# Starting the first half of the tokens ahead of the second half in a small transformer tower

## What was changed

The images are laid out in two halves of three pieces (`x0` with the weights, 576 KB a piece; `x1`, 512 KB a piece), and the first pack of constants is fetched between them. The first half of the tokens is embedded, normalised and sent through the feed-forward, queries, keys and values while the second half is still in an earlier stage. The root of the second half's normalisation goes to GpSimd (as a power of minus one half). The scores of the third attention step are sent before the second half's queries and keys. Several fillers go, are shortened or move; the pair before the last turn of the attention goes. The high part of the up weights is made after the last attention step's shift, the low part in two halves behind the two residual additions; the centring of the down weights is split too.

```diff
         def _(sp):
-            for k in range(KCH):
-                sp.dma_start(x_sb[:, k, :], x[k]).then_inc(sem(f"x_loaded{k}"), 16)
+            for n in range(KCH // 2):
+                sp.dma_start(x0_sb[:, n, :], x0[n]).then_inc(sem(f"x_loaded0_{n}"), 16)
             sp.dma_start(A[:, :], pack_a).then_inc(sem("pack_a_loaded"), 16)
+            for n in range(KCH // 2):
+                sp.dma_start(x1_sb[:, n, :], x1[n]).then_inc(sem(f"x_loaded1_{n}"), 16)
             sp.dma_start(Bp[:, :], pack_b).then_inc(sem("pack_b_loaded"), 16)
...
+            def conv_products(g, n):
+                pe.wait_ge(sem(f"x_loaded{g}_{n}"), 16)
+                piece = x1_sb if g else x0_sb
+                for k in range(2):
                     for s in range(2):
+                        m = mm(PS[HALF * s:HALF * s + HALF, 4 + g, 0:HC], x0_sb[:, n, PAIR + k * D:PAIR + (k + 1) * D],
+                               piece[:, n, (2 * k + s) * HC:(2 * k + s + 1) * HC],
+                               start=(n == 0 and k == 0), stop=(n == KCH // 2 - 1 and k == 1))
+                if n == KCH // 2 - 1:
+                    m.then_inc(sem(f"conv_summed{g}"), 1)
...
-            stay_awake(7, 7)
-            for k in range(KCH):
-                conv_products(k)
-                if k < KCH - 1:
-                    stay_awake(1, 7)
...
+            stay_awake(7, 3)
+            conv_products(0, 0)
+            stay_awake(1, 3)
+            conv_products(0, 1)
+            stay_awake(1, 3)
+            conv_products(0, 2)
+            stay_awake(2, 3, 256)
+            pe.wait_ge(sem("pack_a_loaded"), 16)
+            centre_embedding(0)
+            conv_products(1, 0)
+            conv_products(1, 1)
+            turn_embedding(0)
+            conv_products(1, 2)
+            pe.wait_ge(sem("pack_b_loaded"), 16)
+            mm(PS[:, 2, 0:1], b("proj"), b("bv"), start=True, stop=True).then_inc(sem("proj_bv"), 1)
+            ffn_up("ffn1", h0, (0, 2), 0)
+            centre_embedding(1)
+            stay_awake(1, 3, 256)
+            ffn_down("ffn1", 0, FFN1_BANKS[0])
+            stay_awake(1, 3)
+            queries_keys1(0)
+            turn_embedding(1)
+            values1(0)
+            pe.wait_ge(sem("proj_bias_made"), 1)
+            ffn_up("ffn1", h0, (0, 2), 1)
             pe.wait_ge(sem("vo_set"), 3)
-            for w in range(W8):
+            scores1(0)
+            ffn_down("ffn1", 1, FFN1_BANKS[1])
+            scores1(1)
+            turn1(0)
+            scores1(2)
+            queries_keys1(1)
+            values1(1)
+            mix1(0)
+            turn1(1)
+            for w in range(3, W8):
                 scores1(w)
-                if w == 1:
-                    stay_awake(2, 1)
-                if w >= 1:
-                    turn1(w - 1)
-                if w >= 2:
-                    mix1(w - 2)
-            stay_awake(2, 6)
+                turn1(w - 1)
+                mix1(w - 2)
             turn1(W8 - 1)
...
-            pe.wait_ge(sem("up_split"), 1)
+            pe.wait_ge(sem("up_split"), 2)
...
+            gelus("ffn1", (0, 2), 0, lambda: squares0(1))
...
             values1(0)
+            gelus("ffn1", (0, 2), 1)
+            bring_table(ACT.Exp)
+            act.wait_ge(sem("ffn1_down"), 2)
+            f(half(f1, 1), PS[:, FFN1_BANKS[1], 0:HC], ACT.Identity, bias=b("ff2_b")).then_inc(sem("f1_ready1"), 1)
...
+            pool.wait_ge(sem("ln0_sq_sum"), 2)
+            g_.tensor_scalar(std[:, 4:8], sq_sums[:, 4:8], 1.0 / D, EPS, ALU.mult, ALU.add).then_inc(sem("ln0_above"), 1)
+            pool.wait_ge(sem("ln0_above"), 1)
+            g_.tensor_tensor(rstd[:, 4:8], std[:, 4:8], minus_half[:, 4:8], ALU.pow).then_inc(sem("ln0_rstd"), 1)
...
+            sum_squares("ln0", 0)
+            invert("ln0", 0, rstd, std)
+            normalised0(0)
+            place0(0)
+            v.tensor_scalar(half(emb, 1), PS[:, 5, 0:HC], a("conv_b"), None, ALU.add).then_inc(sem("emb_ready1"), 1)
+            sum_squares("ln0", 1)
...
+            normalised0(1)
+            keys1(0)
+            place0(1)
+            first_slots1(0, range(3))
...
+            ve.wait_ge(sem("up_w_loaded"), 16)
+            v.tensor_scalar(up_hi[:, :], up_w[:, :], a("ln2"), None, ALU.mult).then_inc(sem("up_high"), 1)
             divide("att1", 5, 1, HEADS, HD)
...
                                        in1=half(h0, g), op0=ALU.add, op1=ALU.add).then_inc(sem("ffn2_in"), 1)
+                up = slice(g * CH * P, (g + 1) * CH * P)
+                v.scalar_tensor_tensor(out=up_lo[:, up], in0=up_w[:, up], scalar=a("ln2"), in1=up_hi[:, up].bitcast(F32),
+                                       op0=ALU.mult, op1=ALU.subtract).then_inc(sem("up_split"), 1)
...
-            centre("down", down_w[:, :], DOWN_AT[CH] // D).then_inc(sem("down_centred"), 1)
+            block_sums("down", down_w[:, :], DOWN_AT[CH] // D)
...
+            less_means("down", down_w[:, :], DOWN_AT[CH] // D).then_inc(sem("down_centred"), 1)
```

More of the change, by code:

```diff
@@ L61 @@
 XW = 2 * COLS + D
+PAIR = 4 * HC
 PACK_A = dict(ident=P, conv_b=1, centring=P, pos=N, ln_w=1, ln_b=1, ln2=1)
@@ L83, in columns, with build @@
     raise KeyError(name)
-def build(nc, x, pack_a, pack_b, pack_c, pack_d, pack_e, out):
+def build(nc, x0, x1, pack_a, pack_b, pack_c, pack_d, pack_e, out):
     with ExitStack() as ctx:
@@ L124, in build @@
         shared_h = sb("shared_h", [P, CH * 2 * COLS])
-        x_sb = shared_x[:, :].rearrange("q (k c) -> q k c", k=KCH)
+        x0_sb = shared_x[:, 0:KCH // 2 * (PAIR + 2 * D)].rearrange("q (n c) -> q n c", n=KCH // 2)
+        x1_sb = shared_x[:, KCH // 2 * (PAIR + 2 * D):KCH * XW].rearrange("q (n c) -> q n c", n=KCH // 2)
         kf = sb("kf", [P, COLS])
@@ L245, in build @@
         ROUTE_TURN = 2 * CH - 2
-        CENTRED_BANKS = (6, 1)
+        CENTRED_BANKS = (6, 7)
+        QKV_AT = (((0, 0), (1, 0), (4, 0)), ((1, 0), (5, HC), (5, 0)))
+        FFN1_BANKS = (6, 1)
         block = ctx.enter_context(nc.Block())
@@ L278, in stay_awake, with centre_embedding, turn_embedding @@
                     mm(PS[:, bank, 0:cols], idle_bf[:, 0:P], idle_bf[:, 0:cols], start=True, stop=True)
-            def conv_products(k):
-                pe.wait_ge(sem(f"x_loaded{k}"), 16)
-                for g in range(2):
+            def conv_products(g, n):
+                pe.wait_ge(sem(f"x_loaded{g}_{n}"), 16)
+                piece = x1_sb if g else x0_sb
+                for k in range(2):
                     for s in range(2):
[L285 to L289, removed]
+                        m = mm(PS[HALF * s:HALF * s + HALF, 4 + g, 0:HC], x0_sb[:, n, PAIR + k * D:PAIR + (k + 1) * D],
[3 more added lines that the diff above has]
+                    m.then_inc(sem(f"conv_summed{g}"), 1)
+            def centre_embedding(g):
+                pe.wait_ge(sem(f"emb_ready{g}"), 1)
+                for u in (2 * g, 2 * g + 1):
+                    t = mm(PS[:, CENTRED_BANKS[g], (u % 2) * P:(u % 2 + 1) * P], emb[:, u * P:(u + 1) * P], a("centring"),
+                           start=True, stop=True)
+                t.then_inc(sem("emb_centred"), 1)
+            def turn_embedding(g):
+                pe.wait_ge(sem("ln0_normed"), g + 1)
+                for u in (2 * g, 2 * g + 1):
+                    t = tp(PS[:, 4 + g, (u % 2) * P:(u % 2 + 1) * P], normed[:, u * P:(u + 1) * P], ident)
+                t.then_inc(sem("emb_turned"), 1)
             def ffn_up(name, src, u_banks, g):
@@ L299, in ffn_up, with ffn_down @@
                 t.then_inc(sem(name + "_up"), 1)
[L301 to L310, removed]
+            def ffn_down(name, g, bank):
+                for m in range(2):
+                    pe.wait_ge(sem(name + "_gelu"), 2 * g + m + 1)
+                    for s in range(2):
+                        r = slice(HALF * s, HALF * s + HALF)
+                        t = mm(PS[r, bank, 0:HC], b("ff2")[:, m * D:(m + 1) * D],
+                               hidden[:, m, s, g * HC:(g + 1) * HC], start=(m == 0), stop=(m == 1))
+                t.then_inc(sem(name + "_down"), 1)
             def values(src, w, wide, bank, g):
@@ L317, in values, with queries_keys1, values1 @@
                 return t
-            pe.wait_ge(sem("idle_made"), 1)
-            stay_awake(7, 7)
-            for k in range(KCH):
-                conv_products(k)
-                if k < KCH - 1:
-                    stay_awake(1, 7)
[L327 to L354, removed]
+            def queries_keys1(g):
+                (q_bank, q_at), (k_bank, k_at), _ = QKV_AT[g]
+                pe.wait_ge(sem(f"f1_ready{g}"), 1)
+                mm(PS[:, q_bank, q_at:q_at + HC], b("wq"), half(f1, g), start=True, stop=True).then_inc(sem("q1_mm"), 1)
+                mm(PS[:, k_bank, k_at:k_at + HC], b("wk"), half(f1, g), start=True, stop=True).then_inc(sem("k1_mm"), 1)
+            def values1(g):
                 values(f1, b("wv"), D, 4 + g, g).then_inc(sem("v1_mm"), 1)
@@ L364, in scores1 @@
```

(113 more changed lines are left out.)

## The program it belongs to

```python
h = einsum('bnp,dp->bnd', patches, conv_w) + conv_b
h = layer_norm(h, ln_w, ln_b)
h = h + sinusoidal_pe
identity = h
h = gelu(h @ w1.T + b1) @ w2.T + b2                  # the feed-forward
h = windowed_attention(h, qkv_w, qkv_b, proj_w, proj_b)
h = h + identity
identity = h
h = gelu(h @ w1.T + b1) @ w2.T + b2 + identity       # the same weights again
...
```

## The kernel as it stood

| what | value |
|---|---|
| median of three runs | 127.46 us (127.26 to 127.82) |
| the profiled execution | 127.24 us, span 125.4 us |
| TensorE products, busy | 114.8 us (91%) |
| VectorE, busy | 85.1 us (68%) |
| ScalarE, busy | 62.9 us (50%) |
| GpSimd, busy | 16.9 us (13%) |
| fillers (`stay_awake`) | 32 products, 10.6 us |
| split of the up weights on VectorE | 1.68 us (high, from 17.39) and 3.15 us (low, from 19.11) |

### Profiler output for the unedited kernel

How to read it: one execution, slowest core, us unless ns; L and a number is a source line. 1 busy time by engine, 2 the same in 40 slices (tenths; PEclk the granted TensorE clock), 3 DMA queues, 4 the chain that set the end, 5 groups by cost and what they waited for, 6 DMA issues and landing times.

```text
span 125.4 us, 2355 instructions
## 1 busy us (share of the span) xinstructions
PE 114.8 (91%) x920; PEld 75.9 (60%) x920; DVE 85.1 (68%) x183; ACT 62.9 (50%) x124; POOL 16.9 (13%) x40
## 2 busy tenths in 40 slices
PE   5989999969999989999699999799999999989950
PEld 2334564827777854777386987687878774315550
DVE  0000599799998155468888762489689987999951
ACT  4000568974332357536676438467376557145330
POOL 7400009400000000000022004071011240000000
PEclk9999999999999999999999999999999999999998
DMA  4999980000000000000000000000000000000003
GB/s 129 376 404 422 420 343 13 0 0 0 0 5 3 5 0 0 3 0 5 0 0 0 0 5 0 0 5 0 0 0 0 0 0 3 5 0 0 0 0 84
DMA packets 2682, 6.99 MB, mean 56 GB/s; under 512 B 1264, under 2 KB 1392, under 8 KB 2544
## 3 DMA queue, kind: packets, MB, share of 16 engines
q1 hardware_dynamic: 2128, 6.72, 13.7%
q10 hardware_dynamic: 544, 0.13, 0.5%
HBM read 6.59 MB, written 0.26 MB: 55 GB/s over the span
## 4 chain that ended last, share of the span: by engine, by line
PE 71%; DVE 13%; DMA 5%; issue 3%; ACT 3%; POOL 2%; SPq 1%; POOLq 1%; DVEq 0%; ACTq 0%
PE PS L632 7%; PE PS L633 7%; PE PS L394 5%; DMA shared_x<-x_dram 5%; PE PS L308 4%; PE PS L515 3%; PE PS L380 3%; PE PS L640 3%; PE PS L297 3%; PE PS L371 3%; PE PS L286 3%; PE PS L501 3%; PE PS L404 2%; PE PS L649 2%; PE PS L671 2%
## 5 line engine op out<-in xcount | busy, mean ns | idle before, releaser
L632 PE MATMUL PS<-xf,up_hi 128*128 128x512 f32 x44 | 17.7, 402 | 0.0
L633 PE MATMUL PS<-xf,up_lo 128*128 128x512 f32 x44 | 17.4, 395 | 0.0
L1291 DVE TENSOR_TENSOR shared_h<-PS,shared_f 128x512 f32<-128x512 f32 x22 | 14.9, 682 | 3.2 <-ACT shared_f L893 2.7
L893 ACT ACTIVATE shared_f<-PS 128x512 f32<-128x512 f32 x22 | 13.0, 595 | 6.4 <-PE PS L633 6.4
L278 PE MATMUL PS<-idle_bf 128*128 128x512 bf16 x32 | 10.6, 437 | 1.3 <-POOL idle_bf L930 1.3
L1123 DVE TENSOR_REDUCE top<-PS 128x8 f32<-128x512 f32 x12 | 8.3, 689 | 2.6 <-PE PS L515 1.2
L632 PEld LDWEIGHTS PS<-xf,up_hi 128*128 128x128 f32 x44 | 8.3, 188 | 2.1 <-DVE shared_h L1291 0.2
L797 ACT ACTIVATE probs<-PS 128x512 f32<-128x512 f32 x8 | 4.8, 597 | 9.3 <-PE PS L380 9.3
L1049 DVE TENSOR_SCALAR kf<-PS,pack_a_sb 128x256 f32<-128x256 f32 x1 | 0.5, 484 | 13.2 <-PE PS L286 13.2
L731 ACT ACT_TABLE_LOAD x7 | 9.0, 1283 | 0.8 <-PEq L1496 0.7
L633 PEld LDWEIGHTS PS<-xf,up_lo 128*128 128x128 f32 x44 | 8.3, 188 | 1.8
(11 more groups left out here) (192 smaller groups left out, 219.8 us busy)
## 6 DMA issues: line engine op xcount, KB each, us to landing
shared_x<-x_dram SPq DMA_DIRECT2D x6, 544.0 KB, 6.7
up_w<-pack_d_dram SPq DMA_DIRECT2D x1, 1408.0 KB, 11.8
pack_c_sb<-pack_c_dram SPq DMA_DIRECT2D x1, 796.5 KB, 13.0
pack_b_sb<-pack_b_dram SPq DMA_DIRECT2D x1, 455.0 KB, 9.2
down_w<-pack_e_dram SPq DMA_DIRECT2D x1, 352.0 KB, 13.5
pack_a_sb<-pack_a_dram SPq DMA_DIRECT2D x1, 162.0 KB, 8.6
out_dram<-normed SPq DMA_DIRECT2D x2, 64.0 KB, 1.8
out_dram<-normed ACTq DMA_DIRECT2D x2, 64.0 KB, 2.0
```

The source lines that it names most:

```text
L632: mm(up, up_hi[:, at:at + P], moving, start=True, stop=False)
L633: mm(up, up_lo[:, at:at + P], moving, start=False, stop=True).then_inc(sem("up_mm"), 1)
L893: f(gate[:, n % UPBUF, :], PS[:, UP_BANKS[n % UPBUF][0], :], ACT.Silu).then_inc(sem("gated"), 1)
L1291: v.tensor_tensor(hh[:, ch, :, g * HC:(g + 1) * HC], PS[:, UP_BANKS[n % UPBUF][1], :].rearrange("q (s c) -> q s c", s=2), gate[:, n % UPBU ...
```

## A guess before measuring

Up to the first feed-forward product, the images and then one dependent chain bound the kernel before; from there TensorE is nearly always busy. 127.46 - 2.4 (lead) - 0.3 (fillers) + 0.1 (weights) gives about 124.9 us, range 124.0 to 126.4.

## On the chip

Faster: a run takes 1.1% less time than it did.

The changed kernel takes 125.91 us (median of four runs, 125.84 to 126.17) against 127.47 us. The ratio is 0.9886 with a 95% interval of 0.9870 to 0.9902: faster by 1.56 us, or 1.1%. The profiled execution took 125.92 us; its span is 124.1 us.

What follows compares the result with a forecast made beforehand.

Steps and rivals of the forecast that it cites:

- The start of the first half: At the front: the first feed-forward product starts near 14.0 instead of 17.10, 3.1 us earlier.
- The loss behind it: To the second mixing's end: about 15.4 us of products, few waits, ending near 29.4 to 29.6; 2.4 us stay.
- waits of half-sized pieces: Up to the end of the second mixing: about 0.6 us of the 3.1 us goes back to these.
- The fillers before the last turn: Last attention step: losing two fillers gains 0.3 us, since shifted scores were there at 40.28 and the turn at 40.64.
- The moved weights: On VectorE: split up-weight work of 1.68 and two times about 1.57 us fits elsewhere, about 0.1 us at risk.

## Review

### Why the prediction was right, and which of its terms were mis-sized

**The outcome.** The prediction said faster, 124.9 us with a range of 124.0 to 126.4; the kernel takes 125.91 us instead of 127.47. Direction and range held; the predicted gain of 2.6 us was 1.56.

**The main cause.** The gain comes from the first half's earlier start, which the order of the transfers allows: with the first half's images and the first pack ahead of the second half's, the first feed-forward product starts at 14.13 us instead of 17.10. When both halves' images were again sent in turn, TensorE kept busy as before, and all that follows left as changed, that product started at 17.02 and the kernel took 128.72 us: the earlier start is worth 128.72 - 125.91 = 2.81 us. The same run shows the other side: without the lead, the rest of the change is 1.31 us slower than the kernel before (ratio 1.0102, 1.0069 to 1.0134). So the net 1.56 us is about 2.8 won at the front and about 1.3 given back behind it.

**The start of the first half: right.** From 1.40 us for 544 KB the prediction put the first feed-forward product near 14.0, behind the second half's last sums and the second pack; it starts at 14.13, and the chain of waits has those sums and then the second pack's product right before it.

**The loss behind it: the waits were the term that was mis-sized.** The prediction added up TensorE's products, 15.4 us from the first feed-forward product to the end of the second mixing (the mixing of the second attention step), and left up to 0.2 us for waits, so that 2.4 us of the lead should stay. The stretch took 16.22 us (14.13 to 30.35) and 1.56 us stayed. The products are not what failed: in the run without the early start, where the same stretch took 16.21 us, TensorE was busy 14.92 us of it, even 0.5 less than summed. It waited for the other 1.3 us, and not for 0.2. In the trace of the changed kernel it waits 0.20 us for GELU, then for the bias copy (0.25 us in the run with the centring of the down weights later, whose record there is complete), 0.40 for the placing of the second half (its scaling and the adding of the positions) and 0.35 for the second half's GELU: each half goes alone through these steps, and the next product in TensorE's program is one that needs their result. That these waits are why the sum came out short is read from the traces; no run shortened one of them alone.

The prediction also called the 0.6 us that it gave back "waits of half-sized pieces". By its own sum they are products: 15.4 us against the 14.81 that the same stretch took before, because the second half's centring and turn (0.71 and 0.38 us) now fall into it. And the kernel before waited 1.20 us in that stretch too, for the first two shifts of the attention.

**The scores of the third step: not seen as a term.** The prediction counted their products in the new order and gave them no part of their own. With these scores put behind the second half's queries, keys and values, the kernel took 126.68 us, 0.77 more than the changed kernel: VectorE stood idle 1.38 us before the third maximum, where otherwise it goes on at once. From 31.02 us to the last shift the chain of the changed kernel lies on VectorE's maxima and shifts, and no longer on TensorE as before, so that such a delay reaches the end. By the medians about half of the net gain hangs on that one move, more than the 0.2 to 0.4 us that was expected of it even after the change's trace was read.

**The fillers before the last turn: 0.3 us predicted, 0.1 found.** The prediction took the turn to go on 0.36 us after the shifted scores, as the chain of the kernel before has it (40.64 after 40.28). By the timeline it had started at 40.48, beside the end of the fillers. Without them it starts at 38.77, after 38.71; from the end of the last shift to the end of the turn it is 0.72 us instead of 0.80.

**The moved weights: 0.1 us predicted, 0.35 found, from another operation.** The split up weights fit beside the projection and the second feed-forward, as forecast. The delay came from the centring of the down weights, whose second part (0.80 us on the chain) now stands in front of the second attention's divisions. Moved behind the third attention's last shift, it no longer held them up: from the values to the sum of squares it took 2.43 us instead of 2.78. The time was then 125.66 us, whose interval overlaps that of the changed kernel. With the weights' parts and the late fillers alone put into the kernel before, it took 127.75 us (ratio 1.0038, 1.0019 to 1.0058). So the gain does not come from freeing VectorE and TensorE of that work by itself. Whether the early start could be used with the split of the up weights still in the first feed-forward is not shown: no run puts it back into the changed kernel.

**How the parts add up.** In the two profiled executions, 1.56 us of lead at the second mixing, 0.08 won at the last turn and 0.34 lost before the divisions make 1.30 us, and the spans differ by 1.3. That the medians differ by 1.56 as well, the same as the lead at the second mixing, is chance. The forecast of 2.6 us thus had 0.84 too much in the lead, 0.2 in the fillers and 0.25 in the weights; that the time still fell inside the range owes something to the width of the range.

**The granted clock: 1.00 in the changed kernel, 0.50 for a time in one experiment.** In the changed kernel it is 1.00 in every window that was read of the first 72 us; TensorE's waits there between 14 and 23 us are 0.20 to 0.57 us long. With the images of both halves in turn and TensorE's changed order left as it was, the clock was 0.50 from 12 to 16 us, and the kernel took 130.43 us, in which the late first half has its part too. Ahead of that stand two waits of 1.18 and 1.30 us for images. With both halves together and the fillers between their groups the longest wait between two groups was 1.03 us (ahead of 8.18), and the clock was 1.00 in each window of the first 24 us. What brought the clock down is not shown by a run of its own.

### What to carry to other kernels

When a stage waits for all of its input but works on parts, order the transfers by the part that is used first, and price the lead where it arrives and not where it starts: here 2.97 us at the first feed-forward product became 1.56 at the end of the second mixing and 1.3 at the end of the span. A sum of one engine's products leaves out its waits where two halves alternate (15.4 us summed here, 16.22 us taken); walk the chain of the smaller pieces through the other engines, and look which other product is ready in each of their waits. Compare waits over the same stretch of work and not between the same two times: a stage that starts earlier brings its own work and waits with it. Look also for the engine that each stage feeds: one group of scores sent early kept VectorE working (1.38 us idle without it) and was worth about half of the net gain (0.77 of 1.56 us).

### What the runs showed of the hardware

With the images of both halves in turn, two idle stretches of TensorE of 1.18 and 1.30 us, with one group of sums and a filler between them, were followed by a granted clock of 0.50 (12 to 16 us); the eight products of 256 columns behind the second took 1.98 us, where the changed kernel has 1.08. With the groups taken as they arrive and a filler between each two, the same transfers went with a clock of 1.00 up to 24 us; the longest idle stretch between two groups was 1.03 us.

The column of the granted clock does not tell of every slow group: the first eight sums took 1.95 us in the changed kernel (from 4.40) and 1.32 us in the kernel before (from 4.39), where later groups of the same size take 1.08, and in both kernels the window from 4 to 8 us has 1.00. Why is not shown.

A turn of four 128x128 blocks took 0.60 us behind two fillers, beginning 0.20 us after its input was there, and 0.66 us without them, beginning 0.06 us after it; so dropping fillers that count 0.54 us on the chain gained 0.08 us.

GpSimd's power of minus one half on 128x4 values took 1.01 us in the changed kernel, between 17.23 and 18.24, against 0.30 and 0.18 us for ScalarE's root and VectorE's reciprocal on the other half. It cost nothing by the trace: the second half's turn, which needs it, stands behind the first half's keys in TensorE's program and came at 19.16.
